# Attention: two small fp32 products become fp32r products, and the softmax inverses are worked out later

### What does this kernel compute?

```python
q = jnp.einsum('oc,bcn->bon', Wq, xt)      # xt: (4, 256, 3136)
k = jnp.einsum('oc,bcn->bon', Wk, xt)
v = jnp.einsum('oc,bcn->bon', Wv, xt)
energy = jnp.einsum('bon,bom->bnm', q, k)
attn = jax.nn.softmax(energy, axis=-1)
out = jnp.einsum('bcm,bnm->bcn', v, attn).reshape(B, C, H, W)
return gamma * out + x
```

### What does the change do?

The diagonals become fp32r tiles (rounded when DVE writes them), and so does a copy of the ones made once. `spread_max` is then one fp32r product of the rounded maximum instead of one fp32 product. The inverse is split into a rounded half and the rest, each with its own diagonal, and `spread_inverses` is two fp32r products. `inverses` has two more small operations and one more `spread`, and it moves from the end of its chunk's stage to behind tile 2 of the next stage (to the start of `scores_of` after the last chunk of an image, and to the very end for the last chunk of all). `spread_inverses`, `scale_out` and the addition of the residual each move back by two tiles.

```diff
--- before.py
+++ after.py
@@ -68,7 +68,7 @@
 FRING = 4
 LAG = 3
 
-AT_SPREAD, AT_SCALE, AT_ADD, AT_RESIDUAL = 4, 8, 12, 20
+AT_INVERSE, AT_SPREAD, AT_SCALE, AT_ADD, AT_RESIDUAL = 2, 6, 10, 14, 20
 AT_NORM, AT_SPLIT = 6, 9
 AT_NORM_TWO, AT_SPLIT_TWO = 16, 19
 
@@ -83,7 +83,7 @@
 V_STEPS = 21
 V_TURN = 22
 V_FIRST = 4
-AT_SPREAD_ONLY, AT_SCALE_ONLY = 1, 3
+AT_SPREAD_ONLY, AT_SCALE_ONLY = 3, 5
 ONE = 1
 
 XP_RING = 3
@@ -275,8 +275,12 @@
     p_sum = place("p_sum", [PART, CHUNK])
     o_at = cursor[0]
     o_buf = place("o_buf", [PART, HALVES, CHUNK])
-    diag = place("diag", [QSUB, 4, QSUB])
-    inv_diag = place("inv_diag", [QSUB, 4, QSUB])
+    diag = place("diag", [QSUB, 4, QSUB], F32R)
+    ones_r = place("ones_r", [QSUB, PART], F32R)
+    inv_diag = place("inv_diag", [QSUB, 4, QSUB], F32R)
+    inv_diag_lo = place("inv_diag_lo", [QSUB, 4, QSUB], F32R)
+    inv_hi = place("inv_hi", [QSUB, 4], F32R)
+    inv_lo = place("inv_lo", [QSUB, 4])
     max_q = place("max_q", [QSUB, 4])
     inv_q = place("inv_q", [QSUB, 4])
     l1_end = cursor[0]
@@ -411,6 +415,7 @@
     max_turned = sem("max_turned")
     maxq_done = sem("maxq_done")
     diag_done = sem("diag_done")
+    ones_rounded = sem("ones_rounded")
     maxb_done = sem("maxb_done")
     sub_done = sem("sub_done")
     exp_done = sem("exp_done")
@@ -1273,6 +1278,8 @@
                                       t_hi[:, h, px].bitcast(F32), ALU.subtract)\
                         .then_inc(proj_lo, 1)
 
+            copy(ones_r[:, :], ones[0:QSUB, :]).then_inc(ones_rounded, 1)
+
             def running_max(n, i):
                 if i == 0:
                     return
@@ -1296,7 +1303,7 @@
                 return dve.tensor_tensor(
                     out[:, :, :],
                     ident[0:QSUB, 0:QSUB].unsqueeze(1).to_broadcast([QSUB, 4, QSUB]),
-                    values[:, :].unsqueeze(2).to_broadcast([QSUB, 4, QSUB]), ALU.mult)
+                    values.unsqueeze(2).to_broadcast([QSUB, 4, QSUB]), ALU.mult)
 
             def maxima(g):
                 dve.wait_ge(max_turned, g + 1)
@@ -1304,17 +1311,23 @@
                                   ps[0:QSUB, BANK_MAX, :].rearrange("p (a n) -> p a n", a=4),
                                   AX.X, ALU.max).then_inc(maxq_done, 1)
                 dve.wait_ge(maxq_done, g + 1)
-                spread(max_q, diag).then_inc(diag_done, 1)
+                spread(max_q[:, :], diag).then_inc(diag_done, 1)
 
             def inverses(g):
 
                 dve.wait_ge(l_done, ONE + g + 1)
                 dve.reciprocal(inv_q[:, :], ps[0:QSUB, BANK_SUM, 0:4]).then_inc(inv_step, 1)
-                dve.wait_ge(inv_step, 2 * g + 1)
+                dve.wait_ge(inv_step, 4 * g + 1)
                 dve.tensor_scalar(inv_q[:, :], inv_q[:, :], c1("gamma")[0:QSUB], None,
                                   ALU.mult).then_inc(inv_step, 1)
-                dve.wait_ge(inv_step, 2 * g + 2)
-                spread(inv_q, inv_diag).then_inc(inv_diag_done, 1)
+                dve.wait_ge(inv_step, 4 * g + 2)
+                copy(inv_hi[:, :], inv_q[:, :]).then_inc(inv_step, 1)
+                dve.wait_ge(inv_step, 4 * g + 3)
+                dve.tensor_tensor(inv_lo[:, :], inv_q[:, :], inv_hi[:, :].bitcast(F32),
+                                  ALU.subtract).then_inc(inv_step, 1)
+                spread(inv_hi[:, :].bitcast(F32), inv_diag).then_inc(inv_diag_done, 1)
+                dve.wait_ge(inv_step, 4 * g + 4)
+                spread(inv_lo[:, :], inv_diag_lo).then_inc(inv_diag_done, 1)
 
             def scale_out(g):
                 dve.wait_ge(inv_spread, g + 1)
@@ -1366,15 +1379,18 @@
                             split(n)
                     if following and not ahead and i % 2:
                         t_low(b, i // 2)
+                    if late and i == AT_INVERSE:
+                        inverses(g - 1)
                     if late and i == AT_SCALE:
                         scale_out(g - 1)
                 if following and not ahead:
                     t_low(b, T_UNITS - 1)
                 if ahead:
                     maxima(g + 1)
-                inverses(g)
 
             def scores_of(n, before):
+                if n:
+                    inverses(n - 1)
                 for i in range(NMT):
                     running_max(n, i)
                     if i > V_FIRST:
@@ -1397,6 +1413,7 @@
                 batch(b, True)
                 scores_of((b + 1) * NCH, b)
             batch(BATCH - 1, False)
+            inverses(NALL - 1)
             scale_out(NALL - 1)
 
 
@@ -1581,6 +1598,8 @@
                     products(ps[:, u % SRING, 0:CHUNK], pairs).then_inc(proj_done, 1)
             pe.wait_ge(proj_lo, T_UNITS + USLACK)
 
+            pe.wait_ge(ones_rounded, 1)
+
             def query(t, slot, k):
                 return xq_slot(t, slot)[:, k]
 
@@ -1660,7 +1679,7 @@
 
             def spread_max(g):
                 pe.wait_ge(diag_done, g + 1)
-                mm(ps[:, BANK_MAX, 0:CHUNK], ones[0:QSUB, :],
+                mm(ps[:, BANK_MAX, 0:CHUNK], ones_r[:, :],
                    diag[:, :, :].rearrange("p a n -> p (a n)")).then_inc(maxb_done, 1)
 
             def sum_up(g):
@@ -1674,9 +1693,10 @@
                 ins.then_inc(l_done, 1)
 
             def spread_inverses(g):
-                pe.wait_ge(inv_diag_done, g + 1)
-                mm(ps[:, BANK_SUM, 0:CHUNK], ones[0:QSUB, :],
-                   inv_diag[:, :, :].rearrange("p a n -> p (a n)")).then_inc(inv_spread, 1)
+                pe.wait_ge(inv_diag_done, 2 * g + 2)
+                products(ps[:, BANK_SUM, 0:CHUNK],
+                         [(ones_r[:, :], t[:, :, :].rearrange("p a n -> p (a n)"))
+                          for t in (inv_diag, inv_diag_lo)]).then_inc(inv_spread, 1)
 
             def stage(b, j, ahead, late, following):
                 g = b * NCH + j
```

### Where does the old version spend its time?

One profiled execution on the slowest core, in us unless ns is written; L12 is line 12 of the kernel. 1 busy time (PEld: TensorE's weight loads), 2 busy tenths in 40 slices (PEclk: granted clock), 3 DMA queues, 4 the chain that ended last, 5 costly groups with the idle time before them and its releaser, 6 DMA issues.

```text
span 2895.3 us, 45786 instructions
## 1 busy us (share of the span) xinstructions
PE 2707.1 (94%) x12574; PEld 2292.8 (79%) x12574; DVE 2260.6 (78%) x3348; ACT 1700.8 (59%) x3088; POOL 1585.8 (55%) x1084
## 2 busy tenths in 40 slices
PE   7985888888886999999999999999999999999997
PEld 3884555656655999888899889888899889999995
DVE  3766999999997687777768777867777885777777
ACT  5434455555555566666566666656666665666665
POOL 3548999999992144444424444533444451444545
PEclk9997988888887999999999999999999999999999
DMA  6002122222224311111421111242111123000100
GB/s 198 1 0 65 54 75 73 67 74 72 75 89 163 105 52 64 44 55 52 130 76 65 57 44 44 81 139 67 46 44 44 57 89 128 14 26 25 38 13 19
DMA packets 127221, 189.96 MB, mean 66 GB/s; under 512 B 23378, under 2 KB 116882, under 8 KB 127122
## 3 DMA queue, kind: packets, MB, share of 16 engines
q1 hardware_dynamic: 127122, 188.75, 20.6%
HBM read 117.99 MB, written 51.38 MB: 58 GB/s over the span
## 4 chain that ended last, share of the span: by engine, by line
PE 74%; issue 12%; DVE 9%; ACT 2%; DMA 1%; DVEq 1%; POOL 1%; SPq 0%; POOLq 0%; ACTq 0%
PE ps L1406 73%; DVE buf L1220 5%; DVE p_lo L1290 1%; DVE p_f L1357 1%; ACT path_w L884 1%; DMA xq_lo<-lo_spill 1%; DVEq L1209 0%; PE ps L1656 0%; PE ps L1497 0%; DMA lo_spill<-xp_lo 0%; POOL o_buf L785 0%; ACT xn L960 0%; ACT p_hi L983 0%; ACT dull L903 0%; DVE o_buf L1323 0%
## 5 line engine op out<-in xcount | busy, mean ns | idle before, releaser
L797 POOL TENSOR_TENSOR p_sum<-p_f,p_sum 128x448 f32<-128x448 f32 (+1 forms) x644 | 761.4, 1182 | 677.8 <-DVE p_lo L1290 675.5
L1406 PE MATMUL ps<-staged,path_w 98*128 98x448 f32 x1792 | 550.4, 449 | 109.4 <-DVE buf L1220 81.0
L1283 DVE TENSOR_TENSOR row_max<-ps,row_max 128x448 f32<-128x448 f32 (+1 forms) x644 | 399.2, 620 | 322.4 <-ACT scores L956 322.1
L1220 DVE SCALAR_TENSOR_TENSOR buf<-ps,buf 128x896 f32<-128x896 f32 x615 | 621.0, 1083 | 16.7 <-PE ps L1406 13.0
L983 ACT ACTIVATE p_hi<-p_f 128x448 fp32r<-128x448 f32 (+1 forms) x700 | 404.1, 577 | 334.4 <-PE ps L1406 329.5
L1406 PEld LDWEIGHTS ps<-staged,path_w 98*128 98x128 f32 x1792 | 371.5, 228 | 288.3 <-DVE buf L1220 229.6
L1290 DVE TENSOR_TENSOR p_lo<-p_f,p_hi 128x448 fp32r<-128x448 f32 (+1 forms) x700 | 541.8, 775 | 2.4 <-ACT p_hi L983 1.1
L1406 PE MATMUL ps<-p_hi,v_hi 128*128 128x448 f32 (+1 forms) x1400 | 523.8, 374 | 18.9 <-DVE p_lo L1290 18.0
L760 POOL TENSOR_TENSOR buf<-buf,buf 128x896 f32<-128x896 f32 x243 | 513.6, 2114 | 33.9 <-ACT buf L913 13.9
L1406 PE MATMUL ps<-xq_hi,t_hi 128*128 (+3 forms) x1400 | 528.2, 377 | 1.3 <-DVE t_lo L1272 1.3
L1406 PE MATMUL ps<-p_hi,v_lo 128*128 128x448 f32 (+1 forms) x1400 | 513.4, 367 | 0.0
(11 more groups left out here) (193 smaller groups left out, 2736.2 us busy)
## 6 DMA issues: line engine op xcount, KB each, us to landing
xq_hi<-hi_spill SPq DMA_DIRECT2D x43, 448.0 KB, 3.9
xq_lo<-lo_spill SPq DMA_DIRECT2D x43, 448.0 KB, 4.6
x_ring<-in_x SPq DMA_DIRECT2D x28, 448.0 KB, 8.2
staged<-y_hi SPq DMA_DIRECT2D x224, 56.0 KB, 1.9
x_again<-in_x SPq DMA_DIRECT2D x28, 448.0 KB, 3.4
s_spill<-buf SPq DMA_DIRECT2D x28, 448.0 KB, 3.2
x_res<-s_spill SPq DMA_DIRECT2D x28, 448.0 KB, 4.2
out<-o_buf SPq DMA_DIRECT2D x28, 448.0 KB, 2.9
```

The costliest lines, as they stand in the source:

```text
L797: pool.tensor_tensor(p_sum[0:m, :], p_f[0:m, i % FRING], (p_f[0:m, 0] if i == 1 else p_sum[0:m, :]), ALU.add)\
L1220: dve.scalar_tensor_tensor(acc, ps[:, s:s + 2, 0:CHUNK], 0.0, acc if i or like else x_again[0][:, :, :], ALU.max, ALU.add).then_inc(dve_re ...
L1283: dve.tensor_tensor(row_max[0:m, :], ps[0:m, i % SRING, 0:CHUNK], scores[0:m, 0] if i == 1 else row_max[0:m, :], ALU.max)\
L1406: return nc.tensor.matmul(out, lhsT, rhs, start=start, stop=stop)
```

### How long did it take before?

| | |
|---|---|
| median of 3 runs | 2898.14 us (2897.69 to 2903.34) |
| profiled execution | 2897.07 us, span 2895.3 us |
| busy share of the span | PE 94%, PEld 79%, DVE 78%, ACT 59%, POOL 55% |
| chain of waits that ended last | PE 74%, issue 12%, DVE 9% |
| a stage both `ahead` and `late`, 2027.10 to 2091.40 us | PE 64.01 of 64.30 us busy, DVE 49.84, ACT 41.96, POOL 30.31 |

### Faster or slower?

The kernel now needs 0.86% more time.

| | before | after |
|---|---|---|
| median | 2897.91 us (4 runs) | 2923.88 us (4 runs) |
| profiled execution, span | 2895.3 us | 2920.3 us |

The changed kernel is slower: the ratio is 1.0086, 95% interval 1.0074 to 1.0097; the medians differ by 26 us.

A forecast was written before the change was run, and what follows sets the result against it. The prediction took TensorE as the bound, busy all but 0.3 of 64.3 us in a stage. Its terms, +6 us, -3 us and a 1 us loss, were summed as +2 to +4 us; it predicted 2899 us, range 2880 to 2909.

The forecast's parts named there:

- the cheaper products save TensorE about 0.9 us for a chunk: Spreads on TensorE: maximum saves 0.55 us, inverses 0.35; 25 us over 28 chunks if nothing else moved.
- DVE's chain of inverses takes 2.0 us: DVE behind a stage's first subtraction: reciprocal, factor, rounding, rest and two diagonals add up to 2.0 us.
- the low halves of tiles 1 and 2 come late and TensorE waits some 0.7 and 0.5 us: Stage start: tile 1's low half at about 2099.7, wanted at 2099.05; tile 2 late through POOL's sum; waits 1.2 us.
- gain and loss nearly cancel in the 20 middle stages: Stages both ahead and late: waits of 1.2 us eat the 0.9 us gain; +0.3 us each, +6 us.
- the last chunk and the tail lose 1 us: End of the kernel: last chunk, with no scores to hide behind, and tail lose 1 us together.
- the other chunks keep a gain: Chunks outside the 20 stages, last one apart: 4 x 0.55 + 3 x 0.35, -3 us.
- the strongest way to the other side: Stages: DVE's chain about 1 us shorter or absorbed, most of 25 us kept, about 2876 us; faster overall 0.38.

### Why was the prediction wrong?

The prediction was 2899 us, range 2880 to 2909; measured were 2923.88. Its own terms add up to 4 us more than before, 2902 us, so its point stood 3 us below its sum; that explains little of the miss.

The main cause of the outcome lies in the three seams between images (the last stage of an image and the scores of the next one's first chunk), which took 19 us of the 25 us between the profiled spans. The change adds the residual behind tile 14 instead of 12. In the last stage of an image SyncE stores that output ahead of the load of the sixth key chunk (a chunk of pixels from which TensorE makes the next image's keys), in one queue and in order. In the second seam the load went out 4.4 us later, and TensorE, which had waited 0.81 us for it before, waited 5.63 us, with about 1.5 us more at the lower clock behind it. Over the three seams this wait grew from 2.2 to 16.1 us. With the load put ahead of the store, and all else as changed, the kernel took 2903.50 us; with the addition alone moved in the kernel before, it took 2916.47 instead of 2899.14.

The waits for DVE's low halves in the stages cost as much again: with the inverses behind tile 6 the changed kernel took 2904.85 us. But this cost was forecast, and the cheaper products paid for most of it. With both costs taken away the kernel took 2883.48 us, 13 us less than before the change.

Step by step:

- That the cheaper products save TensorE about 0.9 us for a chunk: with the inverses at a place where they hold nobody up (behind tile 6) the 20 middle stages, which make the scores of the next chunk and finish the chunk before, took 63.33 us instead of the 64.05 before the change. So 0.7 us of it came through; no run had the cheaper products alone.
- That DVE's chain of inverses takes 2.0 us: it held the next subtraction back by 2.37 less 0.54, that is 1.8 us. The forecast was a little high.
- That the low halves of tiles 1 and 2 come late and TensorE waits some 0.7 and 0.5 us: both waits are in the trace, with 0.61 and 0.21 us. The second was forecast too long. The chain behind it, POOL's sum late and DVE's subtraction waiting 1.26 us for it, is as forecast.
- That gain and loss nearly cancel in the 20 middle stages, +0.3 us each and +6 us in all: measured +0.17 us each, +3.5 us. The mechanism was right, the size a little high. Moving the inverses behind tile 6 took 0.9 us out of each stage and confirms it.
- That the last chunk and the tail lose 1 us: measured +1.5 us.
- That the other chunks keep a gain, 4 x 0.55 for the first stages and 3 x 0.35 us for the seams: this is the step that failed. The first stages gained nothing (+0.2 us in all), and the seams lost 19.2 us instead of gaining 1, a miss of 20 us. The forecast counted only what the change does to TensorE and DVE. It left out that `AT_ADD` went from 12 to 14, which moves a store, and did not ask what stands behind that store in SyncE's queue. The kernel before showed it: the load went out 1.1 us behind the store (1890.63 and 1889.57), and TensorE already waited 0.81 us for it, so there was no slack at all at this point. It also left out that the scaling in `scores_of` moved by two tiles, which makes a new wait for `o_buf`, 2.3 us in the three seams.
- As the strongest way to the other side the prediction named that the waits in the stages do not appear, with 2876 us. They appeared. A kernel with both costs taken away came to 2883.48 us, so most of that gain was there to be had, but it needed two repairs and not one.

What stays open: why the four first stages of an image, where DVE has no inverses behind tile 2, gained nothing on average (64.19 us against 64.15). Before the change they differ by up to 0.95 us from one to another. With nothing changed but the addition at tile 14 they took 63.67 us on average, 0.5 us less than in the kernel before, so they vary by about as much as was forecast for them. No run was spent on them.

### What carries over to other kernels?

A step that is moved back on engines with time to spare also moves the store behind it, and with the store all that the same engine issues after it. Before such a move, look in the trace for the load that stands next behind the store, and for whether its reader already waits. Here a wait of 0.8 us said that there was no slack: 4.4 us of delay cost 4.8 us of waiting, and about 1.5 us more at the lower clock. And work moved off one chain, as the inverses were, is to be placed where the tiles have a lead: behind tile 2 the halves were only 1.1 us ahead of TensorE and 1.8 us were put in their way; behind tile 6 the same operations left TensorE waiting 22.1 us for the halves in the whole kernel, against 38.0 behind tile 2 and 18.0 before the change.

### What did the runs show of the hardware?

Behind an idle stretch of 5.63 us TensorE's granted clock was 0.50, the lower of its two levels, for 3.5 us of back-to-back products, and the products followed each other at 0.37 us instead of 0.20. The wait of 0.81 us in the kernel before was not followed by such a stretch. But a long wait is not the only thing that went ahead of one: in the third seam of the kernel before the clock was 0.50 too, from 2354 to 2357 us, where TensorE had been busy 1.26 us of the 3 us from 2350 to 2353. With the products at 0.37 us again, this is in line with that seam's 105.73 us, against 104.27 and 104.24 for the other two.

In the kernel with the inverses behind tile 6, a tiny operation of DVE grew fivefold. The rows of `inv_q` there (duration ns min, median, max):

```profile
L1319 DVE RECIPROCAL inv_q<-ps x28: 169/170/184, 1064.4 to 2898.1; 112x4 f32<-112x4 f32 x28
L1321 DVE TENSOR_SCALAR inv_q<-inv_q,vec x28: 229/1208/1217, 1064.6 to 2898.3; 112x4 f32<-112x4 f32 x28
```

and one instance in its timeline:

```profile
2113.81 0.17 DVE L1319 RECIPROCAL inv_q<-ps 112x4 f32<-112x4 f32 x1
...
2114.02 1.20 DVE L1321 TENSOR_SCALAR inv_q<-inv_q,vec 112x4 f32<-112x4 f32 x1
2114.05 1.15 POOL L802 TENSOR_TENSOR p_sum<-p_f,p_sum 128x448 f32<-128x448 f32 x1 [0.64 <-DVE p_lo L1297]
```

Here the multiplication of 112x4 numbers took 1.20 us beside a POOL addition of 1.15 us, and 0.23 us in the changed kernel, where POOL is idle at that place. The Trainium skill, "SBUF — State Buffer", section "SBUF: two separate sides", says that GpSimd and some kinds of DVE operation take one shared port pair, an exclusive lock held for the whole instruction. This instance agrees in that both operations end together (2115.22 and 2115.20 us), though by the records DVE's started 0.03 us first and was still the one held up; no run here separates the port from other causes. What it cost in the total is not shown; a stage took 63.33 us with it.
